# Warm-up products over whole 128-row tiles, some ahead of the index copies and some behind them

### What is the reference?

```python
def _L0_tok_ref(token_ids, row_emb_W, col_emb_W):      # ids (4, 512)
    rows, cols = _compute_2d_positions(token_ids)      # newlines so far, distance to the last one
    rows = jnp.clip(rows, 0, 99)
    cols = jnp.clip(cols, 0, 199)
    return jnp.concatenate([row_emb_W[rows], col_emb_W[cols]], axis=-1)   # (4, 512, 192)
...
h = _L0_tok_ref(x, L0_tok_row_emb_W, L0_tok_col_emb_W)
h = h + _L0_attn_ref(_layernorm(h, axis=-1), ...)
h = h + _L0_ffn_ref(_layernorm(h, axis=-1), ...)
return h
```

### Which lines change?

Twelve products of 128 rows by 512 columns take the place of the eight products of four rows by 512 columns ahead of the index copies, and three more stand between bc_index(1) and look_up(0). Their operand is `onehot[:, 1, 0, :]`, which VectorE fills with ones at the start of the program; the one-hot of sequence 1, which overwrites this operand, waits until the three products are done.

```diff
             V.memset(tab[:], 0.0).then_inc(s["tab_zero"], 1)
+            V.memset(onehot[:, 1, 0, :], 1.0).then_inc(s["warm_ready"], 1)
             V.memset(rawA[:, DTC + 1:DTC + 2], 0.0)
...
                 if b >= 2:
                     dve.wait_ge(s["h0_ready"], 2 * (b - 1))
+                elif b == 1:
+                    dve.wait_ge(s["warm_done"], 1)
                 V.tensor_scalar(onehot[:, q, 0, :], ps[:, 2 * q, :], part[:, 0:1], None, ALU.is_equal)
...
             pe.wait_ge(s["consts"], 1)
-            for _ in range(8):
-                mm(ps[:, 7, :], pick[:, 0, :], pick[:].rearrange("p b t -> p (b t)"))
+            pe.wait_ge(s["warm_ready"], 1)
+
+            def warm(n):
+                for _ in range(n):
+                    last = mm(ps[:, 7, :], onehot[:, 1, 0, 0:P], onehot[:, 1, 0, :])
+                return last
+
+            warm(12)
             pe.wait_ge(s["tokpos_ready"], 1)
...
             bc_index(0)
             bc_index(1)
+            warm(3).then_inc(s["warm_done"], 1)
             pe.wait_ge(s["tabs_ready"], 1)
             look_up(0)
```

More of the change, by code:

```diff
@@ L285, in build @@
             e1_last_split b1_hi b1_lo b1_split ddiag_ready dummy_ready tokpos_ready tabs_ready idx_bc_ready bcb_ready
-            onehot_ready h0_ready h0_copied var_ready rstd_half rstd_ready nmr_ready first_u_ready u_ready uT_psum
+            onehot_ready warm_ready warm_done h0_ready h0_copied var_ready rstd_half rstd_ready nmr_ready first_u_ready u_ready uT_psum
             uT_copied uT_split xbc_psum tap_ready conv_done silu_done z_psum z_copied xtok_psum xtok_copied
```

### What did one profiled run look like?

The page is one execution under the profiler, slowest core; times in us unless marked ns, Lnnn a source line. Parts: engine busy times, 40 slices in busy tenths (PEclk is TensorE's granted clock), DMA queues, the critical chain, the costliest instruction groups (busy, mean ns, idle before and its releaser), DMA issues.

```text
span 298.6 us, 5862 instructions
## 1 busy us (share of the span) xinstructions
PE 275.7 (92%) x1638; PEld 233.9 (78%) x1639; DVE 212.1 (71%) x602; ACT 169.6 (57%) x352; POOL 162.5 (54%) x204
## 2 busy tenths in 40 slices
PE   5799999889998999998999999999999899999991
PEld 1488888677666777767998989898789799999980
DVE  7689999967996667632467799976888945545540
ACT  1364779998778748478615946323353434544530
POOL 8326999999999722185471451507036533334332
PEclk9999999999999999999999999999999999999998
DMA  4293000000000002102326170224035523222110
GB/s 121 39 241 119 2 1 1 0 2 0 0 2 0 1 3 65 42 10 97 105 70 197 31 237 3 106 58 145 0 88 156 160 68 81 69 69 55 48 53 0
DMA packets 18299, 19.02 MB, mean 64 GB/s; under 512 B 5658, under 2 KB 15383, under 8 KB 18210
## 3 DMA queue, kind: packets, MB, share of 16 engines
q1 hardware_dynamic: 16338, 13.96, 17.6%
q0 software_dynamic: 1936, 4.76, 4.3%
HBM read 13.75 MB, written 6.04 MB: 66 GB/s over the span
## 4 chain that ended last, share of the span: by engine, by line
PE 47%; DVE 11%; ACT 4%; issue 2%; POOL 1%; ACTq 0%; DVEq 0%
PE ps L1611 40%; PE ps L1971 3%; DVE hidT L1557 1%; PE ps L1750 1%; DVE e L1462 1%; DVE xB L1368 1%; ACT xB L913 1%; PE ps L1859 1%; DVE e1r L1457 1%; DVE base L1420 1%; PE ps L1860 1%; ACT hidT L1097 1%; PE ps L1661 1%; DVE begins L1432 0%; ACT e1r L999 0%
## 5 line engine op out<-in xcount | busy, mean ns | idle before, releaser
L1207 DVE SCALAR_TENSOR_TENSOR acc<-ps,convw,acc 128x511 f32<-128x511 f32 (+2 forms) x60 | 44.3, 747 | 4.1 <-ACT acc L854 2.6
L1611 PE MATMUL ps<-e1r,rT 128*128 (+1 forms) x190 | 37.5, 343 | 1.8 <-DVE rT L1451 1.8
L1611 PE MATMUL ps<-e,hidT 128*128 x228 | 37.0, 311 | 0.2 <-issue 0.2
L1611 PEld LDWEIGHTS ps<-e1r,rT 128*128 128x128 f32 (+1 forms) x190 | 30.3, 189 | 6.7 <-issue 2.2
L707 POOL DMA_INDIRECT sorted_rows<-xB,posi x16 | 18.4, 1149 | 30.8 <-DVE posi L1402 26.8
L1611 PEld LDWEIGHTS ps<-e,hidT 128*128 128x128 f32 x228 | 32.9, 189 | 1.3 <-issue 1.0
L1611 PE MATMUL ps<-m,xch 128*128 128x196 f32 x192 | 33.2, 330 | 0.0
L1611 PEld LDWEIGHTS ps<-m,xch 128*128 128x128 f32 x192 | 31.7, 190 | 0.1
L782 POOL DMA_INDIRECT out_h<-acc,ids x19 | 18.9, 997 | 22.8 <-DVE acc L1571 22.0
L1611 PE MATMUL ps<-rT,m1r 128*128 128x512 f32 x120 | 29.9, 402 | 0.0
L1026 ACT CAST rT<-ps 128x128 fp32r<-128x128 f32 x19 | 5.0, 265 | 43.0 <-PE ps L1860 43.0
(11 more groups left out here) (266 smaller groups left out, 654.3 us busy)
## 6 DMA issues: line engine op xcount, KB each, us to landing
BCz<-in_L_ffn_W SPq DMA_DIRECT2D x4, 576.0 KB, 6.4
acc<-sorted_rows SPq DMA_DIRECT2D x19, 98.0 KB, 2.1
acc<-sorted_rows SPq DMA_DIRECT2D x19, 96.0 KB, 2.0
stg<-in_L_ffn_W SPq DMA_DIRECT2D x4, 384.0 KB, 3.4
stg<-in_L_ffn_W SPq DMA_DIRECT2D x8, 192.0 KB, 4.1
sorted_rows<-sorted_rows SPq DMA_DIRECT2D x4, 194.0 KB, 3.4
m<-in_L_attn_mlp_W SPq DMA_DIRECT2D x1, 576.0 KB, 6.3
stg<-in_L_attn_mlp_W SPq DMA_DIRECT2D x1, 384.0 KB, 4.6
```

Of the source, the lines that this page charges most:

```text
L1207: ins = V.scalar_tensor_tensor(acc[:, n % 4, d:S], ps[:, n % 3, 0:S - d], convw[:, n % NCT, k:k + 1], acc[:, n % 4, d:S], ALU.mult, ALU.add)
L1611: return T.matmul(o, l, r, start=start, stop=stop)
```

### How long did it take before?

| what | value |
|---|---|
| time, median of 3 runs | 300.21 us |
| the profiled execution: its own time | 300.35 us |
| the profiled execution: its span | 298.6 us |
| PE busy in the span | 275.7 us, 92% |
| DVE busy | 212.1 us, 71% |
| PE's share of the chain that ended last | 47% |
| DVE's share of that chain | 11% |
| PEclk, the granted TensorE clock in 40 slices, tenths | 9999999999999999999999999999999999999998 |

### Did it help?

About level: a run takes 0.33% less time than it did.

| | before | after |
|---|---|---|
| median of 20 runs, us | 300.1 (299.25 to 301.57) | 299.33 (297.73 to 300.69) |
| ratio, 95% interval | | 0.9967 [0.9953, 0.9982] |
| profiled execution: time, span, us | 300.35, 298.6 | 297.99, 296.2 |
| its mean granted clock | 0.996 | 0.993 |

The kernel became 0.33% faster, clear of its interval. The profiled execution gained 2.4 us of span, the median only 0.8 us, so the profile shows one kind of execution and not the usual one. The mean granted clocks of the 20 executions say the same: four at 0.993 took 297.7 to 298.1 us, the other sixteen, at 0.977 to 0.988, took 298.1 to 300.7.

What follows compares the result with a forecast made beforehand. The prediction took the first 24 us to be a chain through TensorE at its lower pace; starting the uT split 2.0 us earlier gave 298.2 us, set at 298.4 for some absorption by later waits, 8 in 10 between 297.5 and 299.7.

Steps and rivals of the forecast that it cites:

- The first 24 us as a chain through TensorE at its lower pace: Front of the kernel: TensorE bounds the first 24 us, with look-up products at 84 ns each against 47 ns later.
- The higher pace before the look-ups begin: Whole-tile work from about 2.5 us lifts TensorE's pace before look_up(0) at about 10.67, which then ends 1.34 us earlier.
- The sum of 2.0 us, carried to the end: Split of uT starts at about 19.8 instead of 21.80 us; VectorE, busy almost without a gap, carries 2.0 us to the end.
- The idle time ahead of 10.67 does not lose it.: TensorE's idle stretch before look_up(0) at 10.67 us was expected to leave the higher pace in place.
- this case, a time near 300: Pace rises but falls back in the gap before the look-ups, time near 300 us; no separate chance was given.

### Why the gain was real, and smaller than forecast

The forecast was 298.4 us, with 297.5 to 299.7 as its range; measured were 299.33. The direction was right, and the gain was 0.8 us where 1.7 was forecast. The main cause of the measured outcome: the whole-tile products lift TensorE to its higher pace before the look-ups, which is worth 2 us, and most executions lose the pace again in a pause of TensorE before the chain in front is through. Of the 20 executions four kept a granted clock of 0.993 and took 297.7 to 298.1 us; the other sixteen, at 0.977 to 0.988, took 298.1 to 300.7. That the median lies inside the range says little for the mechanism: the executions at 0.992 or more have a median of 298.1 us and the others one of 299.5, and the range holds both. Which of the two the median comes near depends on the share of each, which the forecast did not consider: four of 20 were of the first kind here, and five of seven in a second set of runs of the same kernel.

- **The first 24 us as a chain through TensorE at its lower pace.** Right. A look-up took 3.04 us at half pace and takes 1.69 at full pace, 84 against 47 ns a product. The Trainium skill, "TensorE: Matmul & The Clock Gate", section "What's actually happening", states two levels, 1.2 GHz as the default and 2.4 GHz that activity releases. The trace agrees on two levels: a product of a look-up takes 84 or 47 ns, and the granted clock behind a fall reads 0.50.
- **The higher pace before the look-ups begin, which eight products on four rows had not brought.** Right. In all six profiles of kernels with the twelve whole-tile products the four index copies behind them took 1.03 us instead of 1.88. With the same fifteen products in the same places, but on four rows, look_up(0) took 3.06 us and the median was 299.94 us, ratio 0.9998 [0.998, 1.0015].
- **The sum of 2.0 us, carried to the end: 298.2 us.** Right wherever the pace was kept. Over two sets of runs of the changed kernel, 27 executions, the nine with a granted clock of 0.992 or more took 297.7 to 298.5 us, median 298.08, which is 2.0 us under the 300.1 before. In the first profile the split of the transposed input started at 19.69 us, 2.11 earlier than before, and the span ended 2.4 us earlier. Over all eight profiles, of the kernels before and after and of the variants, the distance from that split to the end of the span is 276.4 to 276.9 us, whether the split starts at 19.63, 20.62, 21.07 or 21.80: in these executions what is gained or lost in front is carried to the end, and next to nothing is absorbed later.
- **"The idle time ahead of 10.67 does not lose it."** This is the step that failed. In a profiled execution of the changed kernel that took 299.92 us the pace was up at 8 us, the granted clock fell to half in the pause of 1.8 us ahead of 10.67, stayed there until past 23 us, and the split of the transposed input was back at 21.80 us. In two other profiles the pace came through a pause of 1.8 to 1.9 us at the same place, so its length does not tell them apart. With the twelve products alone, and so a pause of 2.49 us, the median was 300.05 us. I had named this case, a time near 300, and gave it little weight.
- **The second pause, which the forecast did not see.** At full pace TensorE is done with its first two look-ups and the index copies at 15.06 us, but VectorE's normalised input comes only at 17.4. The change thus opens a new pause of 2.3 us. With the first pause filled, and this one left, five of six executions took 299.0 to 299.3 us, and the profile shows the granted clock at 0.52 from 17.3 to 20 us and the transposes at half pace. This pause does not always lose the pace either: three other profiles have one of 2.1 to 2.3 us at this place and the transposes behind it at full pace.

With both pauses filled by products whose result nobody reads, all five executions took 297.9 to 298.7 us at clocks of 0.993 to 0.997, and the profiled one kept the pace all through the front. With the second pause alone filled it was nine of twelve, at 297.7 to 298.4 us. The unaltered kernel, run beside them, had five of seven, so that the fillings help is not shown by these counts. What is shown is the fall in each pause, in one profile each of the changed kernel and of the kernel with the first pause filled, and that of the kernel with the twelve products alone. The other eighteen of the 27 executions of the changed kernel, at granted clocks of 0.974 to 0.988, took 298.1 to 300.7 us, median 299.5. The median of a kernel like this is a mixture, and it moves with the share of each kind: 299.33 us in 20 runs with four at 0.992 or more, 298.26 in seven runs with five. How many executions fall in the first pause and how many in the second is not settled, since a mean clock does not tell where the fall was.

The same section of the Trainium skill, "TensorE: Matmul & The Clock Gate", says that what watches TensorE's activity runs free of the kernel's start, so that the change of level varies between runs. The profiles agree with such a variation: the twelve products took 4.10, 4.28, 4.44, 4.71, 4.75 and 5.08 us in six profiles, though all began at 2.46 or 2.47. That this is why one execution keeps the pace across a pause and another does not was not tested.

### What carries over to other kernels?

Lifting TensorE's pace early is half of the work; the other half is that no pause follows before the work that is to profit, and a faster TensorE makes new pauses, so look for them in the profile of the changed kernel, and test whether filling them helps, with the unaltered kernel run beside it. Ask whether an engine still waits at the same moment for the same other engine: there the gain stops and the pause begins. One profile can be of the rarer kind of execution; when its gain (2.4 us) and the median's (0.8 us) disagree, list the granted clock of every execution before explaining either.

### What did the runs show of the hardware that was not expected?

Pauses of 1.8, 2.3 and 2.5 us, behind products that ran at the full pace, were followed by half pace in three profiles, with a granted clock of 0.50 to 0.54 behind them. Five other pauses, of 1.8 to 2.3 us, were not. After such a fall the half pace can last long through dense work: from about 10 to past 23 us in one execution, until 13.5 us in another.

The granted clock of a profile shows falls, but not that the pace has not risen yet: before the change it stands at 1.00 while look-ups run at 84 ns a product, against 47 ns later. A mean near 0.99 can thus be a kernel that never lost the pace or one that came to it late; the durations of equal products tell the two apart.
